# Rotary as whole-width products with the norm product on POOL, in a gated cross-attention and local-attention kernel

**Profiler page.** The page is one execution under the profiler, slowest core; times in us unless marked ns, Lnnn a source line. Parts: engine busy times, 40 slices in busy tenths (PEclk is TensorE's granted clock), DMA queues, the critical chain, the costliest instruction groups (busy, mean ns, idle before and its releaser), DMA issues.

```text
span 4200.2 us, 119659 instructions
## 1 busy us (share of the span) xinstructions
PE 3507.7 (84%) x47140; PEld 2710.5 (65%) x47140; DVE 3685.1 (88%) x5726; ACT 2046.5 (49%) x3558; POOL 2771.0 (66%) x1669
## 2 busy tenths in 40 slices
PE   4776888888888888888888888888888888888888
PEld 3555666666666666666666666666666666666666
DVE  5887999976999976999986999985999995999994
ACT  2333555543555543555553555553555553555553
POOL 2334777754777754777764777763777773777771
PEclk8887999999999999999999999999999999999999
DMA  1000000000000000000000000000000000000000
GB/s 36 7 27 7 0 0 0 0 22 6 0 0 0 0 22 6 0 0 0 0 16 12 0 0 0 0 0 27 0 0 0 0 0 27 1 0 0 0 0 20
DMA packets 41120, 25.02 MB, mean 6 GB/s; under 512 B 17996, under 2 KB 39504, under 8 KB 40272
## 3 DMA queue, kind: packets, MB, share of 16 engines
q1 hardware_dynamic: 41040, 23.80, 2.0%
HBM read 21.69 MB, written 2.10 MB: 6 GB/s over the span
## 4 chain that ended last, share of the span: by engine, by line
PE 43%; DVE 39%; ACT 8%; issue 8%; DVEq 1%; POOL 0%; SPq 0%; DMA 0%; POOLq 0%; ACTq 0%
PE banks L539 31%; DVE qk L1003 14%; DVE ssq L986 5%; ACT qkT L466 5%; PE banks L661 4%; DVE t L978 4%; DVE o L1034 3%; PE banks L720 3%; DVE t L989 3%; DVE t L988 3%; PE banks L697 2%; ACT xs_hi L447 1%; PE banks L593 1%; DVE x_l L893 1%; DVE xf L1010 1%
## 5 line engine op out<-in xcount | busy, mean ns | idle before, releaser
L354 POOL TENSOR_TENSOR rinv<-rinv,neghalf 128x16 f32<-128x16 f32 x384 | 1123.3, 2925 | 31.9
L360 POOL TENSOR_TENSOR t<-t 128x1024 f32<-128x1024 f32 x372 | 1056.5, 2840 | 0.0
L1003 DVE TENSOR_TENSOR qk<-t,rinv 128x1024 f32<-128x1024 f32 x384 | 848.4, 2209 | 0.0
L470 ACT ACTIVATE v<-banks 128x512 f32<-128x512 f32 x384 | 229.4, 597 | 835.1 <-PE banks L539 835.1
L352 POOL TENSOR_SCALAR rinv<-ssq 128x16 f32<-128x16 f32 x384 | 95.9, 250 | 706.0 <-DVE ssq L986 706.0
L661 PE MATMUL banks<-ident,qk 128*128 128x128 f32 x3072 | 414.1, 278 | 162.6 <-DVE qk L1003 162.6
L978 DVE TENSOR_TENSOR t<-banks,tab 128x512 f32<-128x512 f32 x768 | 495.6, 687 | 50.7 <-ACT sq L454 9.3
L466 ACT ACTIVATE qkT<-banks 128x1024 f32<-128x1024 f32 x384 | 393.1, 1024 | 300.5 <-PE banks L661 300.5
L661 PEld LDWEIGHTS banks<-ident,qk 128*128 128x128 f32 x3072 | 342.7, 142 | 208.8 <-DVE qk L1003 208.8
L986 DVE TENSOR_REDUCE ssq<-sq 128x16 f32<-128x1024 f32 x384 | 465.6, 1213 | 0.0
L539 PEld LDWEIGHTS banks<-wcur,oT 128*128 128x128 f32 x3072 | 404.4, 193 | 54.0 <-ACT oT L482 22.6
(11 more groups left out here) (128 smaller groups left out, 7293.7 us busy)
## 6 DMA issues: line engine op xcount, KB each, us to landing
wcur<-in_L_ffn_Wqkv_dram SPq DMA_DIRECT2D x6, 1536.0 KB, 6.3
wcur<-in_L_ffn_Wo_dram SPq DMA_DIRECT2D x6, 512.0 KB, 7.3
xr<-in_x_dram SPq DMA_DIRECT2D x4, 512.0 KB, 5.8
ctxs<-in_ctx_dram SPq DMA_DIRECT2D x32, 64.0 KB, 1.8
out_dram<-xr SPq DMA_DIRECT2D x8, 256.0 KB, 2.4
wcur<-in_L_ffn_W_dram SPq DMA_DIRECT2D x6, 341.0 KB
wcur<-in_L_ffn_W_dram SPq DMA_DIRECT2D x6, 128.0 KB
wcur<-in_L_ffn_b_dram SPq DMA_DIRECT2D x30, 0.5 KB
```

The costliest lines, as they stand in the source:

```text
L354: pool.tensor_tensor(rinv[:, k, :, :], rinv[:, k, :, :], neghalf[:, :].rearrange("p (a b) -> p a b", a=2), ALU.pow).then_inc(S("a_rinv"), 1)
L360: pool.tensor_tensor(t1[:, k, :, :, :], t1[:, k, :, :, :], t2[:, k, :, :, :], ALU.add).then_inc(S("a_sum"), 1)
L470: act.activation(v[:, :, :, 0:DH], TB[:, 1, :].rearrange("p (b r d) -> p b r d", b=2, d=DH), ACT.Copy).then_inc(S("a_vs"), 1)
L1003: dve.tensor_tensor(qk[:, :, :, :], t1[:, k, :, :, :], rinv[:, k, :, :].unsqueeze(3).to_broadcast([P, 2, HH, DH]), ALU.mult).then_inc(S("a ...
```

**Starting point.**

| what | value |
|---|---|
| time, median of 3 runs | 4205.27 us (4204.09 to 4209.42) |
| span of the profiled execution | 4200.2 us |
| busy share PE / VectorE (DVE) / ACT / POOL | 84% / 88% / 49% / 66% |
| the same in the stretch 1900 to 1950 us (attention) | 86% / 98% / 54% / 78% |
| qk, norm product on DVE, 128x1024 | x384, mean 2209 ns |
| POOL sum of the products, 128x1024 | x372, mean 2840 ns |
| POOL power for the inverse norms | x384, mean 2925 ns |
| direct product on DVE, 128x512 from PSUM | x768, mean 687 ns |
| square on ACT, 128x512 from PSUM | mean 598 ns |

**Reference program.**

```python
def attn_layer(x, Wqkv, qs, ksc, Wo):      # called with shift_tokens(x)
    q, k, v = jnp.split(x @ Wqkv, 3, -1)   # 16 heads of 64
    q = l2norm(q) * qs
    k = l2norm(k) * ksc
    q = q * cos * scale + rotate_half(q) * sin * scale
    k = k * cos / scale + rotate_half(k) * sin / scale
    out = local_attention(q, k, v)         # window 32, softmax(q k^T * 8)
    return out @ Wo
for i in range(6):
    x = attn_layer(shift_tokens(x), ...) + x
    x = ffn_layer(shift_tokens(x), ...) + x
```

**Change tried.** The rotary tables are laid out for all eight heads. VectorE multiplies QB with its halves swapped into `t2`, then multiplies QB in place in PSUM, then adds the two into `t1`. The next projection waits for this sum (`a_sum`) instead of `a_prod`. The norm product goes to POOL, into a `qk` with two buffers; the copy of the x tile goes from POOL to ACT. `sq` gets two buffers. ACT evicts the q and the k half of the transposes separately, and PE puts the mask matmuls ahead of its wait for them.

```diff
-        tab = sb("tab", [P, 2, 2, DH])
+        tab = sb("tab", [P, 4, HH, DH])
...
-        sq = sb("sq", [P, 2, HH, DH])
+        sq = sb("sq", [P, 2, 2, HH, DH])
-        qk = sb("qk", [P, 2, HH, DH])
+        qk = sb("qk", [P, 2, 2, HH, DH])
...
-                def copy_tile(t):
-                    hold(pool, S("a_xT"), l * TILES + t)
-                    pool.tensor_copy(xc[:, :], xf[:, bass.ds(t, 1), :].rearrange("p one d -> p (one d)")).then_inc(S("a_xc"), 1)
-                def norm_and_add(u, k, first=False, add=True):
-                    cnt = l * UNITS + u + 1
-                    if not first:
-                        pool.wait_ge(S("a_qk"), cnt - 2)
-                    hold(pool, S("a_ssq"), cnt)
+                def inverse_norms(u, k):
+                    n = l * UNITS + u + 1
+                    hold(pool, S("a_ssq"), n)
                     pool.tensor_scalar(rinv[:, k, :, :], ssq[:, k, :, :], NORM_FLOOR, None, ALU.max).then_inc(S("a_floor"), 1)
-                    pool.wait_ge(S("a_floor"), cnt)
+                    pool.wait_ge(S("a_floor"), n)
                     pool.tensor_tensor(rinv[:, k, :, :], rinv[:, k, :, :],
                                        neghalf[:, :].rearrange("p (a b) -> p a b", a=2), ALU.pow).then_inc(S("a_rinv"), 1)
-                    if not add:
-                        return
-                    pool.wait_ge(S("a_prod"), cnt)
-                    pool.tensor_tensor(t1[:, k, :, :, :], t1[:, k, :, :, :], t2[:, k, :, :, :], ALU.add).then_inc(S("a_sum"), 1)
-                copy_tile(0)
-                copy_tile(1)
-                norm_and_add(0, 0, first=True, add=False)
-                norm_and_add(1, 1, first=True, add=False)
-                copy_tile(2)
-                with pool.Fori(1, TILES - 2) as t:
-                    norm_and_add(2 * t, 0)
-                    norm_and_add(2 * t + 1, 1)
-                    copy_tile(t + 2)
-                for u in range(UNITS - 4, UNITS):
-                    norm_and_add(u, u % 2)
+                def normalise(u, k, first=False):
+                    n = l * UNITS + u + 1
+                    if not first:
+                        hold(pool, S("a_tr"), n - 2)
+                    hold(pool, S("a_sum"), n)
+                    pool.wait_ge(S("a_rinv"), n)
+                    pool.tensor_tensor(qk[:, k, :, :, :], t1[:, k, :, :, :],
+                                       rinv[:, k, :, :].unsqueeze(3).to_broadcast([P, 2, HH, DH]), ALU.mult).then_inc(S("a_qk"), 1)
+                for u in range(2):
+                    inverse_norms(u, u)
+                    normalise(u, u, first=True)
+                with pool.Fori(1, TILES) as t:
+                    for k in range(2):
+                        inverse_norms(2 * t + k, k)
+                        normalise(2 * t + k, k)
...
+            def copy_x(l, t):
+                act.wait_ge(S("a_xT"), l * TILES + t)
+                act.activation(xc[:, :], tile_of(xf, t), ACT.Copy).then_inc(S("a_xc"), 1)
             def evac_x(l, t, par):
...
-            def squares_q(l, u, src=QB):
+            def squares_q(l, u, k, src=QB, first=False):
...
                 act.wait_ge(S("a_q"), l * UNITS + u + 1)
-                act.wait_ge(S("a_ssq"), l * UNITS + u)
-                act.activation(sq[:, 0, :, :], src[:, 0, :].rearrange("p (h d) -> p h d", d=DH), ACT.Square).then_inc(S("a_sq_q"), 1)
-            def squares_k(l, u, src=QB):
+                if not first:
+                    act.wait_ge(S("a_ssq"), l * UNITS + u - 1)
+                act.activation(sq[:, k, 0, :, :], src[:, 0, :].rearrange("p (h d) -> p h d", d=DH), ACT.Square).then_inc(S("a_sq_q"), 1)
+            def squares_k(l, u, k, src=QB):
                 act.wait_ge(S("a_k"), l * UNITS + u + 1)
-                act.activation(sq[:, 1, :, :], src[:, 1, :].rearrange("p (h d) -> p h d", d=DH), ACT.Square).then_inc(S("a_sq_k"), 1)
+                act.activation(sq[:, k, 1, :, :], src[:, 1, :].rearrange("p (h d) -> p h d", d=DH), ACT.Square).then_inc(S("a_sq_k"), 1)
...
             def evac_qk(n):
-                act.wait_ge(S("a_tr"), n)
-                act.activation(qkT[:, :, :, :], TB.rearrange("p a (r q) -> p a r q", q=P), ACT.Copy).then_inc(S("a_qkT"), 1)
+                for a, done in enumerate(("a_trq", "a_tr")):
+                    act.wait_ge(S(done), n)
+                    m = act.activation(qkT[:, a, :, :], TB[:, a, :].rearrange("p (r q) -> p r q", q=P), ACT.Copy)
+                m.then_inc(S("a_qkT"), 1)
...
                     evac_qk(n + 1)
+                if k % 2 == 0 and within(i, k, 4):
+                    copy_x(l, 2 * i + k // 2 + 2)
+                if within(i, k, 1):
                     evac_v(n + 1)
...
                 act.activation(oT[:, :, :], RB[:, 0, :].rearrange("p (r q) -> p r q", q=P), ACT.Copy).then_inc(S("a_oT"), 1)
-                if within(i, k, 4):
-                    squares_q(l, s + 4)
                 if within(i, k, 1):
...
                 if within(i, k, 4):
-                    squares_k(l, s + 4)
+                    squares_q(l, s + 4, k % 2)
+                    squares_k(l, s + 4, k % 2)
...
             with act.Fori(0, DEPTH) as l:
+                act.wait_ge(S("f_res"), l * GROUPS)
+                act.wait_ge(S("x_out"), TILES)
+                copy_x(l, 0)
                 evac_x(l, 0, 0)
-                squares_q(l, 0)
-                squares_k(l, 0)
+                copy_x(l, 1)
+                squares_q(l, 0, 0, first=True)
+                squares_k(l, 0, 0)
                 evac_x(l, 1, 1)
-                squares_q(l, 1, RB)
-                squares_k(l, 1, RB)
-                squares_q(l, 2)
-                squares_k(l, 2)
+                squares_q(l, 1, 1, RB, first=True)
+                squares_k(l, 1, 1, RB)
+                squares_q(l, 2, 0)
+                squares_k(l, 2, 0)
                 evac_qk(l * UNITS + 1)
...
                 exps(l * UNITS + 1)
-                squares_q(l, 3)
-                squares_k(l, 3)
+                squares_q(l, 3, 1)
+                squares_k(l, 3, 1)
...
-            def transpose_qk(n):
+            def transpose_qk(n, k):
...
                 pe.wait_ge(S("a_vs"), n - 1)
-                for a in range(2):
+                for a, done in enumerate(("a_trq", "a_tr")):
                     for r in range(PAIRS):
                         m = pe.transpose(TB[:, a, P * r:P * r + P],
-                                         qk[:, a, 2 * r:2 * r + 2, :].rearrange("p h d -> p (h d)"), ident[:, :])
-                m.then_inc(S("a_tr"), 1)
+                                         qk[:, k, a, 2 * r:2 * r + 2, :].rearrange("p h d -> p (h d)"), ident[:, :])
+                    m.then_inc(S(done), 1)
...
-                pe.wait_ge(S("a_qkT"), n)
                 pe.wait_ge(S("a_res"), first if first is not None else n - 2)
...
+                hold(pe, S("a_qkT"), n)
                 for r in range(PAIRS):
...
                 if within(i, k, 1):
-                    transpose_qk(n + 1)
+                    transpose_qk(n + 1, (k + 1) % 2)
...
-                    pe.wait_ge(S("a_prod"), n + 3)
+                    pe.wait_ge(S("a_sum"), n + 3)
                     project(l, 2 * i + k // 2 + 2, k // 2 % 2, k % 2, QB)
...
-                pe.wait_ge(S("a_prod"), l * UNITS + 1)
+                pe.wait_ge(S("a_sum"), l * UNITS + 1)
                 project(l, 1, 1, 0, QB)
-                transpose_qk(l * UNITS + 1)
+                transpose_qk(l * UNITS + 1, 0)
                 scores(l * UNITS + 1, l * UNITS)
                 values(0, 0)
-                pe.wait_ge(S("a_prod"), l * UNITS + 3)
+                pe.wait_ge(S("a_sum"), l * UNITS + 3)
                 project(l, 1, 1, 1, QB)
...
-                        pe.wait_ge(S("a_prod"), (l + 1) * UNITS)
+                        pe.wait_ge(S("a_sum"), (l + 1) * UNITS)
                         shifted(0)
...
-            def heads(a):
-                return a.rearrange("p a (h d) -> p a h d", d=DH)
             half = DH // 2
-            def table(n, lo, hi):
-                return tab[:, n, :, lo:hi].unsqueeze(2).to_broadcast([P, 2, HH, hi - lo])
...
-            def direct(l, u, k, first=False, src=QB):
+            def rotated(l, u, k, src=QB):
...
                 n = l * UNITS + u + 1
-                for a, read in enumerate(("a_sq_q", "a_sq_k")):
+                for read in ("a_sq_q", "a_sq_k"):
                     dve.wait_ge(S(read), n)
-                    if not first:
-                        dve.wait_ge(S("a_sum"), n - 2)
-                        dve.wait_ge(S("a_qk"), n - 2)
-                    m = dve.tensor_tensor(t1[:, k, a, :, :], heads(src)[:, a, :, :],
-                                          tab[:, 0, a, :].unsqueeze(1).to_broadcast([P, HH, DH]), ALU.mult)
-                m.then_inc(S("a_direct"), 1)
-            def crossed(l, u, k, src=QB):
```

(77 more changed lines are left out.)

**Forecast.** VectorE set the pace before; the change's ring of waits was to bound it after, with 7.5 plus 9.1 us making 16.6 instead of 16.82 per pair, some 36 us saved over about 180 pairs: 4168 us, range 4090 to 4235.

**Outcome.** Change in run time: +0.76%.

The changed kernel takes 4237.64 us (median of 4 runs, 4236.67 to 4239.44), beside 4207.35 us for the kernel before: ratio 1.0076, 95% interval 1.0064 to 1.0088. It is slower, although VectorE has much less to do.

The account below looks back on a forecast made before the run.

Parts of the forecast that it names:

- VectorE loses work: VectorE gives up the norm product (2.21 us), gains the sum (about 1.2 us): work falls from about 8.4 to 7.1 us per unit.
- Most of the gain is lost to a ring: Single q/k buffer makes the projection wait for the sum: 7.5 us for steps without a new x tile, 9.1 with.
- Whole-width operations on PSUM cost what the reduction costs: On VectorE, four half-width products of 0.68 us become two of about 1.2 us, by the 1024-element reduction of 1.21 us.
- The way to a slower kernel that I named: In-place PSUM product or swapped halves cost 0.1 to 0.2 us over the reduction, on the ring: about 4260 us; slower 0.22.
- POOL keeps 6 us per unit: POOL exchanges one 1024-wide operation for another and keeps 6 us of work.
- Together 16.6 us instead of 16.82: 0.2 us in about 180 pairs, some 36 us.: Inside attention layers, two steps (7.5 and 9.1 us) take 16.6 us instead of 16.82, saving some 36 us over about 180 pairs.

**Why the forecast missed: the pause was priced, the clock that fell with it was not.**

I forecast 4168 us, faster, with a range of 4090 to 4235; it is 4237.64, slower by 0.8%.

- **VectorE loses work.** Right: 3685.1 to 3226.6 us busy, 1.19 us per unit, near the 1.3 forecast. The norm product was, as thought, in half of the units a collision with POOL's sum (3.23 instead of 1.22 us), whenever the sum had started first. The Trainium skill, "SBUF — State Buffer", section "Who interferes with whom", says that a VectorE instruction with two SBUF inputs contends with a GpSimd one that reads SBUF; the trace before agrees, as the products with one PSUM operand stayed at 687 ns beside the same sum.
- **Most of the gain is lost to a ring.** Right. The one q/k buffer closes a ring of waits: `o` (VectorE's attention output, one in every step), projection, squares, two products, sum, and the next `o`. Forecast 9.1 us for a step with a new x tile and 7.5 us without; measured 9.13 and 7.5 wherever the clock was full. With the sum taken out of the ring, by a direct product that no longer overwrites the buffer and a sum placed behind the x remainder (what is left of the x tile beside its rounded part), the kernel took 3862.62 us.
- **Whole-width operations on PSUM cost what the reduction costs.** Right: 1224 and 1227 ns beside 1208. The way to a slower kernel that I named, a costly in-place product or costly swapped halves, did not occur. The kernel was slower for a reason that I had not named.
- **POOL keeps 6 us per unit.** Wrong, without effect: its norm product takes 1.90 us where the sum took 2.84; with 0.25 and 2.93 us for the inverse norms that is 5.1 us.
- **The failed step: "Together 16.6 us instead of 16.82: 0.2 us in about 180 pairs, some 36 us."** These terms let the x remainder start 3.06 us after `o` instead of 2.04, and took TensorE as equally fast behind it: the clock is in no term and in no rival. The main cause of the slower kernel is that TensorE stands some 1.52 us in every step with a new tile, waiting for that remainder, and in 58 of 180 the granted clock falls from 1.00 to 0.50 (2.4 to 1.2 GHz) around the end of this pause, 0.24 us before it to 0.52 us after. The rest of the projection and the output product then run at half speed, and the step takes 10.36 instead of 9.13 us: 58 x 1.23 = 71 us. With five repeated matmuls put into the pause and nothing else changed, every such step took 9.13 us, the mean granted clock of the kernel rose from 0.944 to 0.966, and the kernel took 4165.06 us: 72.6 us less than the changed kernel, and 40 us below the kernel before, near where I had put it. With the remainder computed ahead of the sum of squares, which shortens both the pause (to 0.39 us) and the ring, it took 3960.96 us.

So the change itself is worth 40 us at full clock (36 forecast), and the clock takes 72.6 us. Why the clock falls in these 58 steps and not in the other 122 stays open. The pauses are alike: 1.51 to 1.52 us in 177 of the 180, 1.22 to 1.50 in the other three, of which two are slow. But the slow steps come in a regular order: inside a layer the next one is the third step with a new tile after the last (51 us later) in 44 cases, the second (34.5 us later) in the other 8, and never the very next. This points to the moment at which a pause falls, and not to its length; no run here moves that moment alone.

**What to carry to other kernels.**

When a change makes TensorE wait in a new place, price the matmuls behind the wait at both clock levels, and look at the granted clock of short stretches there: an average of 0.97 over 100 us looks harmless and held the whole loss. In an in-order queue, put the small operation that another engine waits for (here 0.28 us) ahead of a long one whose result is needed later (here the sum of squares, 1.21 us). And when work leaves the busiest engine, go round the ring that every single buffer closes: an in-place product lengthens it by all that must read the buffer afterwards.

**What the runs showed of the hardware that I had not expected.**

- Around a pause of 1.52 us in otherwise dense matmuls the clock halved in 58 of 180 steps; it was back at its full level by about the end of the output product. Pauses of 0.39 and 0.56 us (1.13 in five steps) at the same place, in other orders of VectorE's work, had no slow step behind them. The Trainium skill, "TensorE: Matmul & The Clock Gate", section "HAM oscillation — how this bites in real kernels", describes the same kind of loss for a kernel with waits on transfers; here the wait is on a VectorE operation of 0.28 us.
- Matmuls whose result is thrown away can pay: five more in every step with a new tile, 900 in all, made the kernel 1.7% faster (4237.64 to 4165.06 us).
- VectorE's 1024-wide product in place in PSUM took 1227 ns, as the one from PSUM to SBUF does (1224) and, in the kernel with the sum taken out of the ring, the sum of two SBUF operands (1217).
- Where VectorE's operation on two SBUF operands and a POOL operation met in these runs, the one that had started first kept its time. In the kernel with the sum taken out of the ring VectorE's sum started first and kept its 1217 ns, while POOL's 16-column operation went from 250 to 1099 ns. In the kernel before, VectorE's product took 3.23 us where POOL's sum was already running (the sum 2.4), and 1.22 us where the product was first (the sum 3.3).
